# Packing the transposed probability tiles of a quad's four heads by fours through PSUM

### What does this kernel compute?

```python
q, k, v = heads(h @ wq), heads(h @ wk), heads(h @ wv)
q, k = q * cos + rot_half(q) * sin, k * cos + rot_half(k) * sin
scores = jnp.einsum('bhqd,bhkd->bhqk', q, jnp.repeat(k, 4, axis=1)) / 8 + causal_bias
attn = softmax(scores)
out = jnp.einsum('bhqk,bhkd->bhqd', attn, jnp.repeat(v, 4, axis=1))
return out.transpose(0, 2, 1, 3).reshape(b, s, 1024) @ wo
```

### Which lines change?

The tiles of a quad's four heads are numbered through: tile t of the quad stands at place t % 4 of its four t // 4, and a four goes through one PSUM bank. A quad has 4 x nk tiles, so its fours are always full. ScalarE copies a four when its last tile is there, in the slot of the unit that ends it. In `prob_t` the tiles stand in the order in which they are numbered. A new semaphore `s_to` counts the units that end inside a four, for the waits that ask whether a unit's tiles are transposed. Evictions go from 624 to 480 on a core.

```diff
-CHUNKS = [(n, part) for n, u in enumerate(UNITS) for part in range(2 if u[6] > CT else 1)]
-CHUNK = {c: n for n, c in enumerate(CHUNKS)}
+NK = [UNITS[4 * j][6] for j in range(len(UNITS) // 4)]
+FOURS = [sum(NK[:j]) for j in range(len(NK) + 1)]
+
+def tiles_of_unit(n):
+    return [(FOURS[n // 4] + t // 4, t % 4) for t in range(n % 4 * NK[n // 4], (n % 4 + 1) * NK[n // 4])]
+
+def fours_ending_in(n):
+    return [four for four, place in tiles_of_unit(n) if place == 3]
+
+OPEN_UNITS = [n for n in range(len(UNITS)) if tiles_of_unit(n)[-1][1] < 3]
...
-        prob_t = cut(2, 2, 2, NT, P)
+        prob_t = cut(2, 4 * NT * P)
...
+        def transposed(engine, n):
+            if n in OPEN_UNITS:
+                engine.wait_ge(s_to, OPEN_UNITS.index(n) + 1)
+            else:
+                engine.wait_ge(s_t, tiles_of_unit(n)[-1][0] + 1)
...
             def transposed_out(n):
-                quad, p, hh, nk = n // 4 % 2, UNITS[n][4], UNITS[n][5], UNITS[n][6]
-                for part in range(2 if nk > CT else 1):
-                    ch = CHUNK[n, part]
-                    k0, k1 = part * CT, min(nk, part * CT + CT)
-
-                    act.wait_ge(s_t, ch + 1)
-                    if n // 4 >= 2:
-                        act.wait_ge(s_pv, n // 4 - 1)
-                    act.activation(prob_t[:, quad, p, hh, k0:k1, :],
-                                   ps_t[:, ch % 2, 0:(k1 - k0) * P].rearrange("p (k n) -> p k n", n=P),
-                                   ACT.Copy).then_inc(s_ev, 1)
+                j = n // 4
+                for four in fours_ending_in(n):
+                    at = (four - FOURS[j]) * CW
+
+                    act.wait_ge(s_t, four + 1)
+                    if j >= 2:
+                        act.wait_ge(s_pv, j - 1)
+                    act.activation(prob_t[:, j % 2, at:at + CW], ps_t[:, four % 2, :], ACT.Copy).then_inc(s_ev, 1)
...
                 if n >= R_PROB:
-                    act.wait_ge(s_t, last_chunk(n - R_PROB) + 1)
+                    transposed(act, n - R_PROB)
...
-                for part in range(2 if nk > CT else 1):
-                    ch = CHUNK[n, part]
-                    if ch >= 2:
-
-                        pe.wait_ge(s_ev, ch - 1)
...
-                    for k in range(part * CT, min(nk, part * CT + CT)):
-                        ins = pe.transpose(ps_t[:, ch % 2, k % CT * P:(k % CT + 1) * P],
-                                           prob[:, n % R_PROB, k * P:(k + 1) * P], ident[:, :])
-                    ins.then_inc(s_t, 1)
+                for k, (four, place) in enumerate(tiles_of_unit(n)):
+                    if place == 0:
+                        if four >= 2:
+
+                            pe.wait_ge(s_ev, four - 1)
...
+                    ins = pe.transpose(ps_t[:, four % 2, place * P:(place + 1) * P],
+                                       prob[:, n % R_PROB, k * P:(k + 1) * P], ident[:, :])
+                    if place == 3:
+                        ins.then_inc(s_t, 1)
+                if n in OPEN_UNITS:
+                    ins.then_inc(s_to, 1)
...
-                pe.wait_ge(s_ev, last_chunk(n) + 1)
+                pe.wait_ge(s_ev, FOURS[j + 1])
...
+                pairs = prob_t[:, j % 2, 0:4 * nk * P].rearrange("p (a h k n) -> p a h k n", a=2, h=2, n=P)
                 for kt in range(nk):
                     for hh in range(2):
                         ins = pe.matmul(
                             head_rows(j)[hh * HD:(hh + 1) * HD],
-                            v_all[:, kt, g * HD:(g + 1) * HD], prob_t[:, j % 2, :, hh, kt, :],
+                            v_all[:, kt, g * HD:(g + 1) * HD], pairs[:, :, hh, kt, :],
                             start=(kt == 0), stop=(kt == nk - 1))
```

More of the change, by code:

```diff
@@ L204 @@
 UNITS, GUS, ITEMS = list(UNIT), list(GU), list(ITEM)
-CHUNKS = [(n, part) for n, u in enumerate(UNITS) for part in range(2 if u[6] > CT else 1)]
-CHUNK = {c: n for n, c in enumerate(CHUNKS)}
-def last_chunk(n):
-    return CHUNK.get((n, 1), CHUNK[n, 0])
 def place_scores():
@@ L597, in build @@
         s_t = sem("s_t")
+        s_to = sem("s_to")
         s_ev = sem("s_ev")
@@ L1081, in gate @@
                 if m < first_gu(l) + 2:
-                    act.wait_ge(s_t, last_chunk(first_unit(l + 1) - R_PROB) + 1)
+                    transposed(act, first_unit(l + 1) - R_PROB)
                 act.activation(sg[:, m % 2, 0:n], bank(m % 2 * 2)[:, 0:n], ACT.Silu).then_inc(s_sg, 1)
@@ L1095, in weigh_expert @@
                 if m < first_gu(l) + 4:
-                    act.wait_ge(s_t, last_chunk(first_unit(l + 1) - 1) + 1)
+                    transposed(act, first_unit(l + 1) - 1)
                 for t in range(tiles_of(l, 1, c)):
@@ L1503, in half @@
                 if m < first_gu(l) + 4:
-                    dve.wait_ge(s_t, last_chunk(first_unit(l + 1) - R_PROB + 1 + yi % 2) + 1)
+                    transposed(dve, first_unit(l + 1) - R_PROB + 1 + yi % 2)
                 dve.tensor_tensor(a_t[:, yi % 2, fh, 0:n], sg[:, m % 2, 0:n], bank(m % 2 * 2 + 1)[:, 0:n], ALU.mult)\
@@ L1884, in transposes @@
                 pe.wait_ge(s_e, n + 1)
-                for part in range(2 if nk > CT else 1):
-                    ch = CHUNK[n, part]
-                    if ch >= 2:
-                        pe.wait_ge(s_ev, ch - 1)
-                    if l > 0 and ch < CHUNK[first_unit(l), 0] + 2:
-                        pe.wait_ge(s_yw, first_gu(l) // 2)
-                    for k in range(part * CT, min(nk, part * CT + CT)):
-                        ins = pe.transpose(ps_t[:, ch % 2, k % CT * P:(k % CT + 1) * P],
-                                           prob[:, n % R_PROB, k * P:(k + 1) * P], ident[:, :])
-                    ins.then_inc(s_t, 1)
+                for k, (four, place) in enumerate(tiles_of_unit(n)):
+                    if place == 0:
+                        if four >= 2:
+                            pe.wait_ge(s_ev, four - 1)
+                        if l > 0 and four < FOURS[first_unit(l) // 4] + 2:
+                            pe.wait_ge(s_yw, first_gu(l) // 2)
+                    ins = pe.transpose(ps_t[:, four % 2, place * P:(place + 1) * P],
[4 more added lines that the diff above has]
+                    ins.then_inc(s_to, 1)
             def spread(j):
@@ L1948, in down @@
                 if m < first_gu(l) + 4:
-                    pe.wait_ge(s_ev, last_chunk(first_unit(l + 1) - 1) + 1)
+                    pe.wait_ge(s_ev, FOURS[first_unit(l + 1) // 4])
                 for t in range(tiles_of(l, 1, c)):
```

### What did one profiled run look like?

One profiled execution on the slowest core, in us unless ns is written; L12 is line 12 of the kernel. 1 busy time (PEld: TensorE's weight loads), 2 busy tenths in 40 slices (PEclk: granted clock), 3 DMA queues, 4 the chain that ended last, 5 costly groups with the idle time before them and its releaser, 6 DMA issues.

```text
span 1365.8 us, 25404 instructions; the slowest of 8 cores (1354.2 to 1365.8 us)
## 1 busy us (share of the span) xinstructions
PE 1244.5 (91%) x8163; PEld 988.4 (72%) x8163; DVE 955.5 (70%) x2345; ACT 984.2 (72%) x2453; POOL 123.8 (9%) x136
## 2 busy tenths in 40 slices
PE   8895999999999988989999999899999999988987
PEld 4763777777778866677777788667777778876766
DVE  6676888876644698897675367898876644557844
ACT  4643888878775778888787567888878874657854
POOL 2341000000002220000000032100000001220001
PEclk9785789999999999999999999999999999989997
DMA  4002121101001231110010013221101001121101
GB/s 128 2 1 90 46 56 45 31 20 30 13 18 43 64 99 43 48 46 18 19 29 10 29 55 88 64 56 45 27 20 24 24 13 44 49 75 39 44 12 28
DMA packets 36225, 55.85 MB, mean 41 GB/s; under 512 B 7808, under 2 KB 17024, under 8 KB 35584
## 3 DMA queue, kind: packets, MB, share of 16 engines
q1 hardware_dynamic: 36096, 54.23, 14.7%
HBM read 32.05 MB, written 0.13 MB: 24 GB/s over the span
## 4 chain that ended last, share of the span: by engine, by line
PE 58%; DVE 17%; issue 15%; ACT 7%; DMA 1%; SPq 1%; POOL 1%; ACTq 0%; DVEq 0%; POOLq 0%
PE ps_o L1917 13%; PE ps_t L1894 10%; PE ps_s L1877 7%; PE ps_s L1878 5%; PE ps_t L1952 4%; PE ps_s L1786 3%; ACT arena L1070 3%; PE ps_s L1788 3%; PE ps_s L1787 3%; DVE ps_s L1469 3%; PE ps_o L1844 2%; DVE qs L1456 2%; DVE arena L1189 2%; DVE arena L655 1%; DVE arena L1441 1%
## 5 line engine op out<-in xcount | busy, mean ns | idle before, releaser
L1469 DVE CUSTOM_DVE_ANT_0 ps_s<-ps_s,masks 128x1024 f32<-128x1024 f32 (+7 forms) x416 | 320.6, 783 | 93.0 <-PE ps_s L1878 91.9
L1047 ACT ACTIVATE arena<-ps_t 128x512 f32<-128x512 f32 (+3 forms) x624 | 294.4, 516 | 108.0 <-PE ps_t L1894 107.2
L1070 ACT ACTIVATE arena<-ps_s,negmax 128x1024 f32<-128x1024 f32 (+7 forms) x416 | 321.8, 774 | 39.0 <-DVE negmax L1469 36.2
L1894 PE MATMUL ps_t<-ident,arena 128*128 128x128 f32 x1920 | 284.4, 277 | 8.0 <-ACT arena L1047 3.6
L1877 PE MATMUL ps_s<-k_hi,qs 128*128 128x512 f32 (+2 forms) x624 | 243.8, 394 | 24.8 <-ACT arena L1070 20.4
L1894 PEld LDWEIGHTS ps_t<-ident,arena 128*128 128x128 f32 x1920 | 223.8, 142 | 52.2 <-issue 30.0
L1917 PE MATMUL ps_o<-arena 128*64 128x256 f32 x1920 | 232.1, 387 | 5.5 <-issue 5.2
L1878 PE MATMUL ps_s<-k_lo,qs 128*128 128x512 f32 (+2 forms) x624 | 215.0, 354 | 0.0
L1917 PEld LDWEIGHTS ps_o<-arena 128*64 128x64 f32 x1920 | 132.3, 137 | 77.9 <-issue 23.0
L1877 PEld LDWEIGHTS ps_s<-k_hi,qs 128*128 128x128 f32 x624 | 119.9, 192 | 71.0 <-issue 49.9
L1506 DVE TENSOR_TENSOR arena<-arena,ps_s 128x512 f32<-128x512 f32 (+1 forms) x112 | 72.4, 647 | 97.1 <-ACT arena L1084 92.9
(11 more groups left out here) (216 smaller groups left out, 1770.8 us busy)
## 6 DMA issues: line engine op xcount, KB each, us to landing
arena<-arena SPq DMA_DIRECT2D x328, 64.0 KB, 2.0
arena<-w_gate_up SPq DMA_DIRECT2D x56, 256.0 KB, 2.6
wqkv<-w_attn SPq DMA_DIRECT2D x28, 192.0 KB, 2.4
arena<-w_down SPq DMA_DIRECT2D x4, 1024.0 KB, 5.9
wo<-w_o SPq DMA_DIRECT2D x28, 128.0 KB, 2.1
wlay<-w_layer SPq DMA_DIRECT2D x4, 133.0 KB, 4.6
hT<-u_feat SPq DMA_DIRECT2D x2, 256.0 KB, 4.4
x<-u_tok SPq DMA_DIRECT2D x1, 512.0 KB, 6.4
```

Source lines behind the costliest of these rows:

```text
L1047: act.activation(prob_t[:, quad, p, hh, k0:k1, :], ps_t[:, ch % 2, 0:(k1 - k0) * P].rearrange("p (k n) -> p k n", n=P), ACT.Copy).then_inc ...
L1070: act.activation(prob[:, n % R_PROB, 0:w], scores_of(n, 0, w), ACT.Exp, scale=-1.0, bias=negmax[:, n % R_ROW:n % R_ROW + 1], accum_out=row ...
L1469: dve.tensor_tensor_reduce(out=scores_of(n, 0, w), in0=scores_of(n, 0, w), in1=mask, scale=1.0, scalar=3e38, op0=ALU.add, op1=ALU.min, acc ...
L1894: ins = pe.transpose(ps_t[:, ch % 2, k % CT * P:(k % CT + 1) * P], prob[:, n % R_PROB, k * P:(k + 1) * P], ident[:, :])
```

### What were the times without the change?

| | |
|---|---|
| time, median of 3 | 1360.27 us (1360.03 to 1369.99) |
| the profiled execution: its time, its span | 1367.49 us, 1365.8 us |
| spans of the cores | 1354.2 to 1365.8 us |
| mean granted clock of a core | 0.957 to 0.977 |
| TensorE busy (matmul) | 1244.5 us, 91% |
| VectorE busy | 955.5 us, 70% |
| ScalarE busy | 984.2 us, 72% |
| chain that ended last, by engine | PE 58%, DVE 17%, issue 15%, ACT 7% |

### What was expected?

The prediction took TensorE to bound long heads and nothing to be full in short ones. It summed 1360.3 - 6 (short heads) + 2 (new wait) to about 1356 us, range 1347 to 1365 us.

### What happened to the run time?

The kernel now needs 1.4% more time.

The changed kernel is slower: the ratio of its time to that of the kernel before is 1.0139, with a 95% interval of 1.0099 to 1.0180. Its undisturbed runs took 1380.84, 1381.58 and 1382.81 us, against 1361.05 us for the median of the kernel before. (Its median over all six runs, 1392.4 us, holds three in which TensorE's clock was lower; they are left out of the ratio.)

A forecast was written before the change was run, and what follows sets the result against it.

The forecast's parts named there:

- What bounds the kernel: TensorE sets the pace in long heads (39.4 of 40 us busy); in short heads no engine is full (TensorE 36.9).
- Fewer evictions: On ScalarE, 115 us of remainder evictions give way to 144 more full ones, 85 us: about 31 us relieved.
- 6 us won with short heads: Short-head stretches of three layers: 40% of 15 us of ScalarE relief becomes time, as sooner evictions let exponentials start sooner.
- 2 us lost to the new wait: Second and third heads of seven-tile quads: TensorE waits for a bank at 24 places, about 5 us at 0.2, taken as 2.
- handshake: At the 24 new bank waits: a delay added to the eviction's 0.588 us, given no size of its own.
- The other side: ScalarE mostly an exponential behind at 24 places: 24 us lost, short heads return nothing, 1384 us; slower by over 1%: 0.08.

### Why was the prediction wrong?

The main cause of the slower time is a wait that the change itself makes, in 12 of 104 quads. A four is the four transposed tiles that fill one bank. With seven tiles to a head, the second and the third head each finish a four with their first or second tile, and after four more tiles, within the same head, TensorE needs that bank back. TensorE stands there 24 times, 15.4 us of idle time in all, among work where it had been full (39.4 of 40 us in the stretch from 300 us). Transposes in a row overlap, each lasting 0.27 us and starting 0.11 us after the one before, so a wait delays TensorE by 0.16 us more than its idle time: 19.3 us for the 24. These twelve quads took 153.2 us instead of 133.5. With only these quads put back to one or two banks per head, the kernel took 0.9958 of the time before (0.9917 to 0.9998), and cores with like granted clocks (0.955 to 0.9625) took 1364.1 us against 1363.0. With only these quads changed, it took 1.0133 (1.0003 to 1.0262), and cores with like clocks 1383.0 us against 1363.0. With all quads by fours, but in these quads the tiles that end a four begun by the head before transposed and evicted one slot earlier, it took 1.0005 (0.9989 to 1.0021).

- **What bounds the kernel.** That TensorE sets the pace with long heads, and nothing is full with short ones, was right, and the first half of it is why the new waits counted in full.
- **Fewer evictions.** 31 us less of ScalarE's work was forecast, by adding up the busy times of the evictions' rows, one for each width. That size was wrong. Instructions on ScalarE overlap their neighbours in the trace, and rows for each width count the overlaps twice. All evictions together went from 294.4 to 275.6 us, 18.8 us less, and ScalarE as a whole from 984.2 to 975.4 us, 8.8 us less.
- **6 us won with short heads.** This failed. 40% of a relief of 15 us for ScalarE was to become time. With only the heads of one to three tiles by fours, the evictions took 13.2 us less and the whole of ScalarE 3.7 us less, and the attention of the four layers took 894.7 us against 894.8. The quads of one tile gained 2.8 us, those of three and four gave 2.7 us back. ScalarE waited 7.8 us more for VectorE's maximum before the exponentials of three and four tiles. That VectorE was busy for 34.6 of 40 us there, which the prediction had in hand, was the sign. Over the whole kernel this part, 0.9972 (0.9925 to 1.0020), can't be told from nothing.
- **2 us lost to the new wait.** This is the step that failed most. The prediction found the wait, its 24 places and its least length: it said "some 0.2 us at least", and in the twelve third heads, where ScalarE was idle, the idle time was 0.25 us. From start to start it was 0.41 us, as the transposes' overlap is lost. The "handshake" had no figure in the sum; it was 0.31 us from the start of the last transpose to the eviction and 0.05 us behind it. Then the prediction took 2 us for all 24, as if other waits would hide most. None was hidden: before the change TensorE never stood within a head. And it priced the eviction as if ScalarE were free when the four was full. In the twelve second heads it was not: the eviction stood behind an exponential, in three of them behind copies of queries as well and in two behind copies of weights, so that TensorE waited 0.65 to 1.81 us, 12.4 us in all. In place of 2 us stand 15.4 us of idle time, 19.3 us of delay. The timeline of the kernel before shows ScalarE as late (a pair of evictions began 2.2 us after the first of its seven transposes), at no cost, since no later tile of that head needed the bank.
- **The other side.** The prediction's case of a loss, 24 us at 1 us a place and 1384 us, had the size nearly and half of the mechanism: ScalarE was behind by an exponential or more in twelve of the 24 places, the second heads, and idle in the other twelve. The mean was 0.64 us of idle time a place, 0.80 us of delay. What was off is that it was held for the unlikely case. The page before had ScalarE busy for 31.7 of 40 us in the stretch from 300 us, so over that stretch it was free for only a fifth of the time.

Transposing the tiles that end such a shared four ahead of the scores of their own slot did not help where ScalarE was late. In one such head the tile came 0.70 us further ahead of the one that needs its bank, and the wait stayed at 1.80 us, as the eviction still stood behind the exponential; at like clocks the kernel still took 1381.3 us against 1363.0. The Trainium skill, Perfetto Trace Analysis, in the section Tensor Engine Instruction (MATMUL, LD_WEIGHTS), calls the queues of ScalarE and VectorE strictly first in, first out; this trace agrees, since a four whose last transpose started at 708.37 us was evicted from 710.25 us, right after the copies of queries and the exponential that stand ahead of it. On an idle ScalarE the same step took 0.31 us.

The same page of the Trainium skill, in the section Optimization Strategy, says that the same gap, repeated on the engine that should be saturated, can mean too little PSUM for the next tile. The trace agrees that the next tile lacked a free bank, in 24 gaps, all at the same tiles; they were gone when the bank's eviction came a slot earlier, with no more PSUM than before.

What stays open: with only the shorter heads by fours, the quads of three and four tiles were slower by 1.0 and 1.7 us. That VectorE's maximum is the reason was read from ScalarE's waits, and not tested by itself. With all quads by fours, those of six tiles took 3.2 us less and those of eight 2.4 us more; neither was looked into. With the shared tile a slot ahead, attention was 2.3 us shorter (892.5 against 894.8 us), which doesn't show in the whole, 1.0005; that is about the width of the measurement.

### What carries over to other kernels?

Before tiles are packed across the borders of the units of a schedule, list for each buffer the instruction that frees it and the one that needs it next, and see whether both now fall within one unit. With two buffers, a unit that begins in the middle of one and runs through the other does so. Then price the wait by when the buffer is full and where the freeing instruction stands in its engine's order, at the busiest moment of the trace, and not by its own duration; and if the engine that waits was full, take the wait in full, and what the restart costs on top (0.16 us a wait here). To mend it, move the freeing instruction in its engine's order; an earlier input alone did nothing where that instruction queued behind other work, and was enough where its engine was idle. And take what an engine is relieved of from its whole busy time, not from the sum of rows that overlap.

### What did the runs show of the hardware?

- From the start of the transpose that fills a bank to the start of its eviction on an idle ScalarE took 0.31 us in all twelve places, the eviction of 128x512 took 0.60 us, and TensorE went on 0.05 us after its end: 0.96 us. With transposes 0.11 us apart, the tile that needs the bank would have to stand nine places behind the one that fills it; that is an estimate from these rows. It stood five places behind (0.55 us), and started 0.41 us late.
- Transposes in a row overlap: each lasts 0.27 us and starts 0.11 us after the one before. A wait of 0.25 us of idle time between two of them delayed the second by 0.41 us.
- An eviction of 128 columns took 289 ns and one of 512 columns 611 to 615 ns, so by their durations four of the one packed into one of the other save 0.54 us. In busy time it was less, as ScalarE's instructions overlap: with 624 evictions turned into 480 the evictions were busy for 18.8 us less and the whole engine for 8.8 us less. That was worth nothing to the time here.
